# Placing edges by destination: comparison numbers and scan resets in PSUM, tallies a chunk ahead of the find

**Profiler page.** The page is one execution under the profiler, slowest core; times in us unless marked ns, Lnnn a source line. Parts: engine busy times, 40 slices in busy tenths (PEclk is TensorE's granted clock), DMA queues, the critical chain, the costliest instruction groups (busy, mean ns, idle before and its releaser), DMA issues. The chain is left out here.

```text
span 12289.6 us, 61280 instructions
## 1 busy us (share of the span) xinstructions
PE 2599.9 (21%) x16974; PEld 2184.8 (18%) x16974; DVE 6031.0 (49%) x9539; ACT 2579.4 (21%) x2563; POOL 7315.0 (60%) x7183
## 2 busy tenths in 40 slices
PE   2555555554000000004700009200032000000005
PEld 2555544443000000003500006100022000000004
DVE  6655544443444424444477774477764222322224
ACT  0111111111222212221134441244421000000001
POOL 0777766665777667773266652466634777477740
PEclk9999999999999999999855559655555555555555
DMA  1400000000333223333355542455532222132220
GB/s 38 171 2 2 2 15 6 7 6 9 96 101 101 89 59 102 101 97 110 115 173 183 187 162 100 141 193 179 183 107 68 95 92 95 59 97 92 95 61 11
DMA packets 457628, 1106.76 MB, mean 90 GB/s; under 512 B 177699, under 2 KB 273045, under 8 KB 399188
## 3 DMA queue, kind: packets, MB, share of 16 engines
q0 software_dynamic: 255936, 474.70, 14.4%
q1 hardware_dynamic: 195076, 625.05, 14.0%
q10 hardware_dynamic: 6288, 3.21, 0.1%
HBM read 614.95 MB, written 487.50 MB: 90 GB/s over the span
## 5 line engine op out<-in xcount | busy, mean ns | idle before, releaser
L824 POOL DMA_INDIRECT slots<-REC,plc_idx x1664 | 1773.8, 1066 | 1204.6 <-DVE plc_idx L636 710.1
L928 POOL DMA_INDIRECT l_swp_G<-table,KVI x1664 | 1578.2, 948 | 827.1 <-issue 500.2
L1229 POOL DMA_INDIRECT l2s_G<-table,OTHI x832 | 861.2, 1035 | 474.4 <-issue 275.9
L1229 POOL DMA_INDIRECT l3s_G<-table,OTHI x832 | 862.2, 1036 | 375.0 <-issue 276.2
L928 POOL DMA_INDIRECT l0i_swp_G<-table,OTHI x832 | 862.8, 1037 | 321.4 <-issue 275.1
L928 POOL DMA_INDIRECT l0o_swp_G<-table,OTHI x832 | 878.5, 1056 | 280.9 <-issue 259.3
L715 PE MATMUL plc_pr<-plc_seen,plc_otf 128*128 128x49 f32 x3328 | 864.3, 415 | 7.1 <-DVE plc_bm L607 7.1
L715 PEld LDWEIGHTS plc_pr<-plc_seen,plc_otf 128*128 128x128 f32 x3328 | 851.9, 328 | 7.4 <-issue 7.4
L1041 DVE SCALAR_TENSOR_TENSOR l_swp_QS<-l_swp_QS,KEEP,l_swp_QX 128x128 f32<-128x128 f32 x1664 | 591.3, 355 | 450.4 <-remote 163.1
L615 DVE COPY plc_seq<-plc_pd 128x392 f32<-128x392 f32 x208 | 118.1, 568 | 1296.6 <-PE plc_pd L695 665.6
L1278 DVE SCALAR_TENSOR_TENSOR l3s_S<-l3s_S,KEEP,l3s_G 128x128 f32<-128x128 f32 x728 | 261.1, 359 | 649.1 <-issue 299.1
(11 more groups left out here) (517 smaller groups left out, 10002.1 us busy)
## 6 DMA issues: line engine op xcount, KB each, us to landing
sums<-l_swp_ROW SPq DMA_DIRECT2D x104, 1088.0 KB
l_swp_QX<-queries SPq DMA_DIRECT2D x104, 1024.0 KB
sums<-l0i_swp_ROW SPq DMA_DIRECT2D x52, 1088.0 KB
sums<-l0o_swp_ROW SPq DMA_DIRECT2D x52, 1088.0 KB
queries<-plc_zrow SPq DMA_DIRECT2D x33, 1664.0 KB
sums<-l3s_ROW SPq DMA_DIRECT2D x52, 1032.0 KB
sums<-l2s_ROW SPq DMA_DIRECT2D x52, 1024.0 KB
table<-t_row SPq DMA_DIRECT2D x98, 512.0 KB, 2.6
```

The costliest lines, as they stand in the source:

```text
L824: pool.indirect_dma_start(out=slots, out_offset=bass.IndirectOffsetOnAxis(ap=idx[:, c % 2, j:j + 1], axis=0), in_=g.REC[:, c * CH + j, :], ...
L928: pool.indirect_dma_start(out=G[:, c % GR, j, :], out_offset=None, in_=table, in_offset=bass.IndirectOffsetOnAxis(ap=index[:, c * CK + j:c ...
L1229: pool.indirect_dma_start(out=G[:, c % GR, j, :], out_offset=None, in_=table, in_offset=bass.IndirectOffsetOnAxis(ap=g.OTHI[:, k, c * CK + ...
```

**Old kernel.**

| what | us |
|---|---|
| median of three runs | 12296.45 |
| the profiled execution's own time | 12291.34 |
| its span in the profile | 12289.6 |
| first scatter of the first placing starts | 286.6 |
| last scatter of the first placing starts | 1559.05 |
| first step of the second placing starts | 1566.23 |
| last scatter of the second placing starts | 3043.75 |
| GpSimd busy in the stretch 300 to 1540 | 884.51 |
| VectorE busy in that stretch | 737.27 |
| TensorE busy in that stretch | 678.71 |
| GpSimd busy in the stretch 1570 to 3030 | 899.51 |
| TensorE busy in that stretch | 773.47 |
| VectorE busy in that stretch | 636.48 |

**Task.**

```python
def _attention_aggregate(h_proj, sender, receiver, attn_vec, num_nodes):
    ...
    e_max = jax.ops.segment_max(e, receiver, num_segments=num_nodes)
    alpha = jnp.exp(e - e_max[receiver])
    alpha_sum = jax.ops.segment_sum(alpha, receiver, num_segments=num_nodes)
    alpha = alpha / (alpha_sum[receiver] + EPS_SOFTMAX)
    msg = h_sender * alpha[..., None]
    return jax.ops.segment_sum(msg, receiver, num_segments=num_nodes)
...
h_in = _attention_aggregate(h_proj, src, dst, a_in, n)
h_out = _attention_aggregate(h_proj, dst, src, a_out, n)
```

**Modification.** A bank of PSUM is set aside while the edges are placed. It holds the row of numbers that digits are compared with (`iota_p`) and the factors that reset the scan at each key (`reset`), both in bf16, written there by TensorE's transposes while the inputs load. The mask `earlier` is built once and not per placing. TensorE's step becomes turn, equal, tally of the next chunk, find of the present one. In the second placing, `pr` has one buffer in place of two, and VectorE picks the ranks before it masks. The first placing's counting of the other key is finished six chunks before its end, in some steps two chunks at once, and its offsets are worked out inside the loop.

```diff
@@ load_inputs @@
+            v.tensor_copy(down_b[:, :], down[:, 0:1].to_broadcast([P, P]))
+            link(v.memset(cut[:, :, :], 1.0))
+            v.memset(cut[:, :, 0:1], 0.0).then_inc(drawn, 1)
+            ...
+        @block.tensor
+        def _(pe):
+            pe.wait_ge(drawn, 1)
+            pe.transpose(g.iota_p[:, :], down_b[:, :], g.ident_b[:, :])
+            ...
+                o = pe.transpose(g.reset[:, q * P:q * P + z], cut_b[0:z, q, :], g.ident_b[0:z, 0:z])
+def counted_at(c):
+    done = NCH - 6
+    return range(c * NCH // done, (c + 1) * NCH // done) if 0 <= c < done else range(0)
@@ place_edges @@
-        pr = s.ps("pr", [P, 2, 512])
+        PRS = 2 if project is None else 1
+        pr = s.ps("pr", [P, PRS, 512])
...
-                compare(v, olo[:, c % 2, :, :], g.iota_b[:, :], digit_chunk(g, k, c, 0)).then_inc(hot_lo, 1)
+                compare(v, olo[:, c % 2, :, :], g.iota_p[:, :], digit_chunk(g, k, c, 0)).then_inc(hot_lo, 1)
...
-                                     reset[:, :, :].rearrange("p h j -> p (h j)"),
+                                     g.reset[:, :],
                                      seq[:, b, :, :].rearrange("p h j -> p (h j)"), 0.0,
...
-                if 0 <= c < NCH:
+                if PRS == 2 and 0 <= c < NCH:
                     keep_earlier(c)
                 if 0 <= c - 1 < NCH:
                     finish(c - 1)
+                if PRS == 1 and 0 <= c < NCH:
+                    keep_earlier(c)
...
-                if count is not None and 0 <= c < NCH:
-                    count_more(c)
+                if count is not None:
+                    for q in counted_at(c):
+                        count_more(q)
+                    if c == NCH - 4:
+                        v.wait_ge(counted, NCH + 1)
+                        link(v.tensor_copy(g.CNT[:, count, :], pc[:, 0:NB]))
+                    if c == NCH - 2:
+                        offsets(v, link, g, count, ...
...
-                if c >= 2:
-                    pe.wait_ge(picked, c - 1)
+                if c >= PRS:
+                    pe.wait_ge(picked, c - PRS + 1)
...
                     turn(c + 1)
                     equal_digits(c + 1)
+                    tally_up(c + 1)
                 if 0 <= c < NCH:
                     find(c)
-                if 0 <= c + 1 < NCH:
-                    tally_up(c + 1)
-                if count is not None and 0 <= c - 1 < NCH:
-                    count_more(c - 1)
+                if count is not None:
+                    for q in counted_at(c - 1):
+                        count_more(q)
@@ gnn_kernel @@
+                        g.earlier = sbi("earlier", [P, CH, P], BF16)
+                        fixed = inputs.enter_context(nc.psum_tensor("fixed", [P, 1024], BF16))
+                        g.iota_p = fixed[:, 0:P]
+                        g.reset = fixed[:, P:P + NB * (CH + 1)]
```

More of the change, by code:

```diff
@@ L21 @@
 NCH = EC // CH
-SPLIT_HIGH = False
 CK = 16
@@ L164, in load_inputs @@
         hi = s.sb("hi", [P, EC], I32)
+        WR = NB * (CH + 1)
+        QR = -(-WR // P)
+        down = s.sb("down", [P, 1])
+        cut = s.sb("cut", [P, NB, CH + 1], BF16)
+        cuts = cut[:, :, :].rearrange("p h j -> p (h j)")
+        pq = s.ps("pq", [P, QR, P], BF16)
+        down_b = s.sb("down_b", [P, P], BF16)
+        cut_b = s.sb("cut_b", [P, QR, P], BF16)
+        drawn, drawn_p = s.sem("drawn"), s.sem("drawn_p")
         full = E // EC
@@ L213, in _ @@
                       allow_small_or_imprecise_dtypes=True).then_inc(made, 1)
+            pool.iota(down[:, :], pattern=[[0, 1]], base=0, channel_multiplier=1,
+                      allow_small_or_imprecise_dtypes=True).then_inc(made, 1)
             pool.iota(g.idle[:, :], pattern=[[1, 1]], base=P * EC + 1, channel_multiplier=1,
@@ L225, in _ @@
             v.memset(g.zeros[:, :], 0.0)
-            v.wait_ge(made, 12)
+            v.wait_ge(made, 13)
             v.tensor_copy(g.iota_b[:, :], g.iota[:, :])
             v.tensor_copy(g.ident_b[:, :], g.ident[:, :])
+            v.tensor_copy(down_b[:, :], down[:, 0:1].to_broadcast([P, P]))
+            link(v.memset(cut[:, :, :], 1.0))
+            v.memset(cut[:, :, 0:1], 0.0).then_inc(drawn, 1)
+            v.wait_ge(drawn_p, 1)
+            for q in range(QR):
+                z = min(P, WR - q * P)
+                o = v.tensor_copy(cut_b[0:z, q, :], pq[0:z, q, :])
+            o.then_inc(drawn, 1)
+            for j in range(CH):
+                v.tensor_copy(g.earlier[:, j, :], g.before[:, :])
             v.wait_ge(loaded, 10 * 16)
@@ L237, in _, with offsets @@
                 v.tensor_scalar(g.TM[:, :, t], types[:, :], float(t), None, ALU.is_equal)
+            v.wait_ge(drawn_p, 2)
             v.tensor_copy(g.REC[:, :, 3], weights[:, :])
             link(v.tensor_copy(g.REC[:, :, 2], keys[:, 2, :]))
+        @block.tensor
+        def _(pe):
+            pe.wait_ge(drawn, 1)
+            pe.transpose(g.iota_p[:, :], down_b[:, :], g.ident_b[:, :])
+            for q in range(QR):
+                z = min(P, WR - q * P)
+                o = pe.transpose(pq[0:z, q, :], cuts[:, q * P:q * P + z], g.ident_b[:, :])
+            o.then_inc(drawn_p, 1)
+            pe.wait_ge(drawn, 2)
+            for q in range(QR):
+                z = min(P, WR - q * P)
+                o = pe.transpose(g.reset[:, q * P:q * P + z], cut_b[0:z, q, :], g.ident_b[0:z, 0:z])
+            o.then_inc(drawn_p, 1)
 def digit_chunk(g, k, c, half):
     return g.DIG[:, k, c * CH:(c + 1) * CH, half:half + 1]
-def offsets(v, link, g, k, counts, totals, earlier, summed, tot, end, has):
-    link(v.tensor_copy(g.CNT[:, k, :], counts))
+def counted_at(c):
+    done = NCH - 6
+    return range(c * NCH // done, (c + 1) * NCH // done) if 0 <= c < done else range(0)
+def offsets(v, link, g, k, totals, earlier, summed, tot, end, has):
     v.wait_ge(summed, 2)
@@ L272, in count_keys @@
         ohi = s.sb("ohi", [P, 2, CH, NB], BF16)
-        if SPLIT_HIGH:
-            apart, squared = s.sem("apart"), s.sem("squared")
-            far = s.sb("far", [P, 2, CH, NB])
         zero = s.sb("zero", [P, P], BF16)
@@ L312, in _ @@
                 compare(v, olo[:, c % 2, :, :], g.iota_b[:, :], digit_chunk(g, k, c, 0)).then_inc(low, 1)
-                if not SPLIT_HIGH:
-                    compare(v, ohi[:, c % 2, :, :], g.iota_b[:, 0:NB], digit_chunk(g, k, c, 1)).then_inc(high, 1)
+                compare(v, ohi[:, c % 2, :, :], g.iota_b[:, 0:NB], digit_chunk(g, k, c, 1)).then_inc(high, 1)
             link = Chain(v, chain)
             v.wait_ge(counted, NCH + 1)
-            offsets(v, link, g, k, pc[:, 0:NB], pt[:, 0:NB], pu[:, 0:NB], summed, tot[:, :], end[:, :], has[:, :])
+            link(v.tensor_copy(g.CNT[:, k, :], pc[:, 0:NB]))
+            offsets(v, link, g, k, pt[:, 0:NB], pu[:, 0:NB], summed, tot[:, :], end[:, :], has[:, :])
         @block.tensor
@@ L456, in place_edges @@
         sent = [s.sem(f"sent{b}") for b in (0, 1)]
-        cleared, reset_ok, zeroed, waited = s.sem("cleared"), s.sem("reset_ok"), s.sem("zeroed"), s.sem("waited")
+        cleared, zeroed, waited = s.sem("cleared"), s.sem("zeroed"), s.sem("waited")
         olo = s.sb("olo", [P, 2, CH, P], BF16)
@@ L462, in place_edges @@
         bm = s.sb("bm", [P, 2, CH, P], BF16)
-        before = s.sb("before", [P, CH, P], BF16)
-        reset = s.sb("reset", [P, NB, CH + 1])
         seq = s.sb("seq", [P, 2, NB, CH + 1])
@@ L577, in _ @@
                 v.memset(zrow[:, :], 0.0).then_inc(zeroed, 1)
[L578 to L582, removed]
             v.tensor_copy(seen[:, 1, :, CH], g.START[:, k, :]).then_inc(seen_ok, 1)
@@ L599, in high_digits @@
                     v.wait_ge(found, c - 1)
-                compare(v, ohi[:, c % 2, :, :], g.iota_b[:, 0:NB], digit_chunk(g, k, c, 1)).then_inc(hot_hi, 1)
+                compare(v, ohi[:, c % 2, :, :], g.iota_p[:, 0:NB], digit_chunk(g, k, c, 1)).then_inc(hot_hi, 1)
             def keep_earlier(c):
@@ L606, in keep_earlier @@
                     v.wait_ge(found, c - 1)
-                v.tensor_tensor(bm[:, c % 2, :, :], pe_q[:, :, :], before[:, :, :], ALU.mult).then_inc(kept, 1)
+                v.tensor_tensor(bm[:, c % 2, :, :], pe_q[:, :, :], g.earlier[:, :, :], ALU.mult).then_inc(kept, 1)
             def count_up(c):
@@ L628, in finish @@
                 v.wait_ge(found, c + 1)
-                v.tensor_tensor(hits[:, b, :, :], pr[:, b, 0:CH * NB].rearrange("p (j h) -> p j h", j=CH),
+                v.tensor_tensor(hits[:, b, :, :], pr[:, c % PRS, 0:CH * NB].rearrange("p (j h) -> p j h", j=CH),
                                 ohi[:, b, :, :], ALU.mult).then_inc(picked, 1)
@@ L640, in count_more @@
                     v.wait_ge(counted, c - 1)
-                compare(v, clo[:, c % 2, :, :], g.iota_b[:, :], digit_chunk(g, count, c, 0))
-                compare(v, chi[:, c % 2, :, :], g.iota_b[:, 0:NB], digit_chunk(g, count, c, 1)).then_inc(hot, 1)
```

(34 more changed lines are left out.)

**Estimate beforehand.** GpSimd was to set the pace: the first placing falls from 12.2 to 10.3 us a chunk (about 200 us less), the second from 14.2 to 11.7 (250 less). The sum, 450 us, gives 11845 us, range 11710 to 11990.

**After the run.** Slower: a run takes 2.1% more time than it did.

| | before | after |
|---|---|---|
| median, us (8 runs each, side by side) | 12297.67 (12272.81 to 12312.73) | 12562.73 (12541.64 to 12570.55) |
| span in the profile, us | 12289.6 | 12535.9 |
| first scatter starts | 286.6 | 280.6 |
| last scatter of the first placing starts | 1559.05 | 1748.4 |
| first scatter of the second placing starts | 1589.5 | 1773.4 |

The ratio is 1.0214 (95% interval 1.0202 to 1.0226): slower, where faster was forecast. The profiled span grew by 246.3 us, and the placings hold all of it: 6.0 us less ahead of the first scatter, 262.0 us more from the first scatter to the last (195.3 of them within the first placing), 9.7 us less behind.

A forecast was written before the change was run, and what follows sets the result against it.

The forecast's parts named there:

- a loop over four engines: First placing before the change: repeats every 12.0 us; counts wait for tallies behind the previous chunk's find, VectorE idling 4.53 us.
- With the tally ahead: Placings: scan and comparisons run under the find; TensorE and VectorE each need about 8.5 us a chunk.
- The long scatters: GpSimd scatters taking up to 1.71 us beside VectorE's scans or comparisons; expected gone with operands in PSUM, leaving 0.96 us.
- GpSimd sets the pace: First placing: GpSimd bounds the chunk, which goes from 12.2 to 10.3 us, times 104, about 200 us less.
- the unnamed stalls of the second placing: Riding count's 538 us in 55 places; if they stay, partly hidden, a chunk goes from 14.2 to 11.7 us, 250 less.
- The rival named: TensorE's stalls enter the first placing, 12.6 us a chunk; second keeps 14.2; end near 12340 us; slower given 0.03.
- Nothing behind the placings changes: Stages after the second placing: no change in time expected.
- the start costs a few us: Copies and resets at the start, with the offsets at the end: a few us, mostly hidden.
- the single find buffer: Find step: one buffer costs nothing, since the hits are read before the next find starts.

**Why the prediction was wrong.**

The forecast was 11845 us, and the kernel took 12562.73. The main cause of the slowdown: while GpSimd scatters, TensorE's signals are raised late, by up to 12 us, and the change makes them late where VectorE waits for them at once. In the first placing the signal of a chunk's tally came 3.91 us behind its matmuls in the mean, against 0.29 before, and a chunk went from 12.27 to 14.11 us; in the second the delay went from 2.64 to 3.44 us and a chunk from 14.02 to 14.72. With the scatters of the first placing held back until all indices were there, the same instructions of the other engines took 8.29 us a chunk, and none of 518 signals was late.

- *The first placing is a loop over four engines, in which VectorE idles 4.53 us a chunk for a tally that stands behind the find.* Right. In the waits of the first placing that plain wait fell from 417.8 us in 92 places to 35.2 in 41.
- *With the tally ahead, TensorE and VectorE need about 8.5 us a chunk.* Right: undisturbed chunks take 8.0 us, and 8.29 is the mean without the scatters beside.
- *The long scatters vanish with the operands in PSUM.* Right: the mean fell from 1066 to 962 ns. Of the scatters that started during a scan of the first placing, 90 of 100 took over 1.2 us before and 0 of 53 after. The Trainium skill, "SBUF — State Buffer", section "SBUF: two separate sides", says that a VectorE operation with two SBUF inputs and a GpSimd operation that reads SBUF exclude each other at the port pair that they share: whichever starts first has it, and the other blocks. The traces agree for the scatter: one that started during a scan with both operands in SBUF took 1.71 us, and those that started during the scan with one in PSUM 0.96; a scatter that was running when the scan started took 0.96 in both kernels.
- *GpSimd sets the pace of the first placing, at 10.3 us a chunk.* This is where it failed: it let the 8.5 us of the other engines run under the scatters, and they hardly do. GpSimd waits 1138.8 us for indices over both placings, against 710.1 before. A chunk beside scatters takes about 20 us, because after the matmuls of the tally are over by the records, their signal still stays out for several us; the next takes 8, while GpSimd has nothing to scatter. Two chunks cost sixteen scatters at 1.27 us and one chunk of 8 us, about 28 us, and the mean is 14.11. (14.11 − 10.3) × 103 = 392 us of the miss.
- *If the unnamed stalls of the second placing stay, partly hidden under GpSimd, a chunk takes 11.7 us.* The same error: those stalls of VectorE's copy of the tallies, 538 us in 55 places, were treated as a fixed sum that belongs to the second placing. (The plain wait beside them is 5.1 us in the mean, 216.2 in 42 places, a little over the 4 to 5 that were read.) They are late signals that come with TensorE's work beside scatters (61 of 102 of the tally's signals there were late already before); they grew to 696.7 us in 52 places there and came into the first placing too (59.6 us became 462.7). (14.72 − 11.7) × 103 = 311 us of the miss. Both together are 703 of the 718 us.
- *The rival named: the stalls grow with TensorE's denser work and come into the first placing, at about 12340 us.* Right in kind, but too cheap (a first placing of 12.6 us a chunk, where it took 14.11), and it had at most the 3% that were given to "slower". That TensorE's work is denser is not enough by itself: forty matmuls per 1.61 us with GpSimd idle had no late signal, and eight more a chunk beside the scatters cost nothing in the old order (12.76 against 12.88 us, one run each).
- *Nothing behind the placings changes; the start costs a few us.* Right: 9.7 us less behind the last scatter, 6.0 less ahead of the first.

Of the two main parts of the change, neither without the other does much: with the operands put back in SBUF and the rest kept the ratio to the kernel before was 0.9986 (0.9972 to 1.0001), with the tally put back behind the find and the rest kept 1.0048 (1.0034 to 1.0061). Together they are 1.0214. So the operands in PSUM, which shorten the scatters, cost 2.3% in the new order. In part that seems to go by the scatters' pace: spread from 1.27 to 1.34 us apart by idle memsets, they let the kernel take 1.0162 (1.0137 to 1.0188). The rest is not settled; VectorE's reading of PSUM itself is a rival that no run excludes. Nor is it shown what TensorE's signals and the scatters (the instructions, or the transfers that they start) share: no run looked past the late signal itself. The smaller parts of the change (the single find buffer, of which the prediction said that it costs nothing, and the counting ahead) were not tried alone. The granted clock is not the cause: the first placing lost most at 1.00, and the second took 14.73 us a chunk at 0.74 and 14.72 at 0.55.

**What to carry to other kernels.**

Where a wait behind a matmul that is over by its record has no releaser that the trace names, look at when the matmul's signal was raised: the modelled end stood 7 us ahead of it here. Such stalls are not to be carried over as a fixed sum when the order of work changes; ask what runs beside them, and try the stage with that engine held back, as here, where one run parted 8.29 from 14.11 us a chunk. And an engine off the path that is made faster can come with a slower path: shorter scatters came with a slower kernel, and idle work between them gave some of it back.

**What the runs showed of the hardware that was not expected.**

- In the kernel after TensorE's signals beside indirect scatters are raised up to 12.3 us behind the modelled end of their matmuls, about half of them over 0.5 us; without scatters beside, 0 of 518 were. What the path between is was not seen.
- In a disturbed stretch of the kernel after TensorE's own small matmuls start late too, in steps: at 1034.50 and 1035.22 (two each), 1036.62, 1038.02, 1038.72 and 1040.82, that is 0.70 to 0.72 us apart or two or three times that, where eight of them take 0.51 us undisturbed. What sets the step is open.
- The 2.4 GHz level against the 1.2 GHz level in the granted clock changed neither eight transposes (1.03 us at both) nor the second placing's chunk (14.73 us at a mean of 0.74, 14.72 at 0.55).
- In the first placing of the kernel before, 100 scatters that started during a scan with both operands in SBUF had a median of 1.72 us; 12 that were already running when the scan started had one of 0.96, and the scan took 1.08 in either case.
- Four memsets of 4 columns ahead of a scatter take 0.21 us and mostly fit into the 0.30 us that lie between scatters anyway: scatters went from 1.27 to 1.34 us apart.
